# Second layer in a newly planned order: three chains woven by needed delay, feed-forward products in half steps

## The edit

`merge` is replaced by `weave`, which walks a clock of estimated microseconds: it takes the first chain, in the order given, whose next step is ready by the delays in `needs`, and if none is ready the one that is ready soonest. The last window now has three chains: the end of sample n's attention, the beginning of sample m, and the hidden products. A step of `h1`, `h2` and `last` on TensorE is cut into two (j or t = 0, 1), which still fill one bank and are drained together after the second. The first norm is cut from `hT` into `stats` (one window earlier) and `norm`, which comes first in the last window and waits for one value product less; the second norm's variance step moves to the end of `out` 1. The amount of computation is unchanged.

```diff
 ATT_FILLS = (((0, 0),), ((1, 0), (3, 384)), ((2, 0),))
 ATT_WIDTH = (512, 512, 256)
-COST = {"hT": 0.9, "proj": 2.6, "tq": 0.45, "tk": 0.45, "max": 1.3, "again": 0.45, "att": 0.9, "values": 1.1, "heads": 0.45, "turn": 0.45,
-        "out": 1.7, "xT": 0.9, "ga": 0.45, "gb": 0.25, "split": 0.0, "up": 0.96, "h1": 3.84, "h2": 3.84, "last": 3.84}
+COST = {"hT": 0.9, "proj": 2.6, "tq": 0.45, "tk": 0.45, "max": 1.6, "again": 0.45, "att": 1.2, "values": 1.1, "heads": 0.45, "turn": 0.45,
+        "out": 1.75, "xT": 0.9, "ga": 0.45, "gb": 0.25, "split": 0.0, "stats": 0.0, "norm": 0.0, "up": 0.96, "h1": 1.9, "h2": 1.9, "last": 1.9}
 
 
 class Fill:
@@ -1004,22 +1004,67 @@
         self.slot, self.nth, self.full, self.free, self.before = slot, nth, full, free, []
 
 
-def merge(lead, attention, feed):
-
-    out = attention[:lead]
-    total = [max(sum(COST[x[0]] for x in y), 1e-9) for y in (attention, feed)]
-    done = [sum(COST[x[0]] for x in out), 0.0]
-    i, j = lead, 0
-    while i < len(attention) or j < len(feed):
-        if j == len(feed) or i < len(attention) and (done[0] / total[0] <= done[1] / total[1]):
-            out.append(attention[i])
-            done[0] += COST[attention[i][0]]
-            i += 1
-        else:
-            out.append(feed[j])
-            done[1] += COST[feed[j][0]]
-            j += 1
-    return out
+def needs(step):
+
+    name, b = step[:2]
+    if name == "hT":
+        return [(("norm", b), 2.0)]
+    if name == "proj":
+        t = step[2]
+        return [(("hT", b), 2.0)] + ([(("proj", b, t - 2), 2.6)] if t >= 2 else [])
+    if name in ("tq", "tk"):
+        return [(("proj", b, step[2]), 3.2 + 0.4 * (name == "tk"))]
+    if name == "max":
+        g, j = step[2:]
+        return [(("max", b, g, j - 1), 3.0)] if j else [(("max", b, g - 1, 2), 2.0), (("tk", b, NT - 1), 1.5), (("tq", b, NT - 1), 1.5)]
+    if name == "again":
+        return [(("max", b, step[2], 2), 2.2)]
+    if name == "att":
+        g, j = step[2:]
+        return [(("att", b, g, j - 1), 2.6)] if j else [(("again", b, g), 1.4), (("att", b, g - 1, 2), 1.8)]
+    if name == "values":
+        g, j = step[2:]
+        return [(("att", b, g, j), (3.4, 4.0, 2.6)[j])] + ([(("values", b, g, j - 1), 0.0)] if j else [(("values", b, g - 1, 2), 1.4)])
+    if name == "heads":
+        return [(("values", b, step[2], 2), 1.4)]
+    if name == "turn":
+        return [(("heads", b, 2 * step[2] + 1), 1.5)]
+    if name == "out":
+        return [(("turn", b, 0), 1.3), (("turn", b, 1), 1.3)]
+    if name == "xT":
+        return [(("out", b, 1), 6.5)]
+    if name == "up":
+        half, i = step[2:]
+        return [(("xT", b), 3.5)] if i == 0 and half == 0 else [(("up", b, half, i - 2), 3.0)]
+    if name in ("h1", "h2"):
+        half, i, j = step[2:]
+        if j:
+            return []
+        if i:
+            return [((name, b, half, i - 2, 1), 1.5)]
+        return [(("up", b, half, NHID - 1), 1.8)] if name == "h1" else [(("h1", b, half, 3, 1), 1.3)]
+    if name == "last":
+        return [(("h2", b, step[2], 3, 1), 1.3)] if step[3] == 0 else []
+    return []
+
+
+def weave(clock, done, chains):
+
+    chains = [list(chain) for chain in chains if chain]
+    out = []
+
+    def ready(step):
+        return max([done.get(x, -1e9) + late for x, late in needs(step)] + [-1e9])
+
+    while any(chains):
+        heads_of_chains = [chain for chain in chains if chain]
+        now = [chain for chain in heads_of_chains if ready(chain[0]) <= clock]
+        chain = now[0] if now else min(heads_of_chains, key=lambda c: ready(c[0]))
+        step = chain.pop(0)
+        clock = max(clock, ready(step)) + COST[step[0]]
+        done[step] = clock
+        out.append(step)
+    return clock, out
 
 
 def weighted(b, g0):
@@ -1040,18 +1085,28 @@
     def there(steps):
         return [x for x in steps if 0 <= x[1] < B]
 
-    o = []
+    o, clock, done = [], 0.0, {}
+
+    def window(*chains):
+        nonlocal clock
+        clock, steps = weave(clock, done, [there(chain) for chain in chains])
+        o.extend(steps)
+
+    def hidden(b, half):
+        return [(name, b, half, i, j) for name in ("h1", "h2") for i in range(4) for j in range(2)]
+
+    def gated_units(b, half):
+        return [("up", b, half, i) for i in range(NHID)]
+
     for b in range(-2, B):
         n, m = b + 1, b + 2
-        o += merge(1, there(weighted(n, 0)), there([("split", b, 0), ("last", b - 1, 1)] + [("up", b, 0, i) for i in range(NHID)]))
-        o += merge(2, there([("heads", n, 1)] + maxima(n, 2) + [("ga", n), ("gb", b)] + maxima(n, 3)),
-                   there([(name, b, 0, i) for name in ("h1", "h2") for i in range(4)]))
-        o += merge(1, there(weighted(n, 2)), there([("split", b, 1), ("last", b, 0)] + [("up", b, 1, i) for i in range(NHID)]))
-        o += merge(2, there([("heads", n, 3), ("turn", n, 0), ("hT", m), ("turn", n, 1), ("proj", m, 0), ("out", n, 0), ("proj", m, 1), ("out", n, 1),
-                             ("tq", m, 0), ("tk", m, 0), ("proj", m, 2), ("tq", m, 1), ("tk", m, 1), ("xT", n), ("proj", m, 3), ("tq", m, 2),
-                             ("tk", m, 2), ("tq", m, 3), ("tk", m, 3)] + maxima(m, 0) + maxima(m, 1)),
-                   there([(name, b, 1, i) for name in ("h1", "h2") for i in range(4)]))
-    o += [("last", B - 1, 1)]
+        window(weighted(n, 0), [("split", b, 0)] + [("last", b - 1, 1, t) for t in range(2)] + gated_units(b, 0))
+        window([("heads", n, 1)] + maxima(n, 2) + [("ga", n), ("gb", b)] + maxima(n, 3), hidden(b, 0))
+        window([("stats", m)] + weighted(n, 2), [("split", b, 1)] + [("last", b, 0, t) for t in range(2)] + gated_units(b, 1))
+        window([("norm", m), ("heads", n, 3), ("turn", n, 0), ("turn", n, 1), ("out", n, 0), ("out", n, 1), ("xT", n)],
+               [("hT", m)] + [("proj", m, 0), ("proj", m, 1), ("tq", m, 0), ("tk", m, 0), ("proj", m, 2), ("tq", m, 1), ("tk", m, 1), ("proj", m, 3),
+                              ("tq", m, 2), ("tk", m, 2), ("tq", m, 3), ("tk", m, 3)] + maxima(m, 0) + maxima(m, 1), hidden(b, 1))
+    o += [("last", B - 1, 1, t) for t in range(2)]
     assert len(set(o)) == len(o)
     return o
...
                 name, b = step[:2]
-                if name == "hT":
+                if name == "norm":
                     if b:
                         u = fills["again", b - 1, QUADS - 1]
                         pool.wait_ge(filled[u.slot], u.full)
                         nc.gpsimd.memset(nat[:, 0:NT, :, HD:HD + 1], 0.0).then_inc(spare_zero, 1)
+                elif name == "stats":
                     power(0, b)
...
             def normalise(i, b, src, dst, ready):
-                nc.vector.tensor_scalar(vareps[:, i], meanvar[:, i, :, 1], LN_EPS, None, ALU.add).then_inc(var_ready[i], 1)
                 dve.wait_ge(rstd_ready[i], b + 1)
...
-                if name == "hT":
+                if name == "stats":
                     dve.wait_ge(x_in[b % 3], 16 * (b // 3 + 1))
                     statistics(0, x[:, b % 3], range(NT))
+                    nc.vector.tensor_scalar(vareps[:, 0], meanvar[:, 0, :, 1], LN_EPS, None, ALU.add).then_inc(var_ready[0], 1)
+                elif name == "norm":
                     if b:
-                        dve.wait_ge(pv_done, 3 * QUADS * b)
+                        dve.wait_ge(pv_done, 3 * QUADS * b - 1)
                     normalise(0, b, x[:, b % 3], xn, hn_ready)
...
                     statistics(1, x[:, b % 3], (2 * i, 2 * i + 1))
                     if i:
+                        nc.vector.tensor_scalar(vareps[:, 1], meanvar[:, 1, :, 1], LN_EPS, None, ALU.add).then_inc(var_ready[1], 1)
                         normalise(1, b, x[:, b % 3], onat, xn_ready)
...
+            def landing(step):
+                u = fills[step]
+                return room[u.slot], filled[u.slot]
...
                 def hidden(step):
-                    name, b, half, i = step
-                    here, full_sem = take(step)
-                    for j in range(2):
-                        if name == "h1":
-                            first = (a_ready, (b * 2 + half) * NHID, 1) if i + j == 0 else None
-                            ins = product(here[:, j * HALF:(j + 1) * HALF], h1T, 2 * i + j, act_a, NHID, first)
-                        else:
-                            first = (h_split, (b * 2 + half) * 8, 2) if i + j == 0 else None
-                            ins = product(here[:, j * HALF:(j + 1) * HALF], h2T, 2 * i + j, act_b, NHID, first)
-                    ins.then_inc(full_sem, 1)
+                    name, b, half, i, j = step
+                    here, full_sem = take(step) if j == 0 else landing(step[:4] + (0,))
+                    if name == "h1":
+                        first = (a_ready, (b * 2 + half) * NHID, 1) if i + j == 0 else None
+                        ins = product(here[:, j * HALF:(j + 1) * HALF], h1T, 2 * i + j, act_a, NHID, first)
+                    else:
```

(40 more changed lines are left out.)

## The program it belongs to

```python
h = _layernorm(x) * (1 + ca) + sa                 # per sample shift and scale
qkv = (h @ w_qkv).reshape(B, S, 3, 16, 16)        # B=8, S=512
Q, K, V = apply_rope(qkv[:, :, 0]), apply_rope(qkv[:, :, 1]), qkv[:, :, 2]
attn = einsum('bqhd,bkhd->bhqk', Q, K) * 16 ** -0.5
attn = softmax(where(causal, attn, -1e6))
out = einsum('bhqk,bkhd->bqhd', attn, V).reshape(B, S, 256)
x = x + ga * (out @ w_proj + b_proj)
h = _layernorm(x) * (1 + cb) + sb
h = silu(tlin(h, w1)) * tlin(h, w2)               # 256 -> 1024, ternary weights, f32
h = gelu(tlin(h, h1))                             # 1024 -> 1024
h = gelu(tlin(h, h2))                             # 1024 -> 1024
x = x + gb * tlin(h, w3)                          # 1024 -> 256
```

## Where the time went without the edit

| What | Value |
|---|---|
| Time, median of 3 runs | 2969.58 us (2963.26 to 2972.77) |
| The profiled execution's own time | 2954.33 us |
| Its span in the profile | 2952.6 us |
| TensorE matmul busy, whole span | 2413.2 us (82%) |
| VectorE, ScalarE, GpSimd busy | 1347.4, 1060.0, 300.4 us |
| Share of TensorE matmuls in the chain that ended last | 39% |
| Costliest TensorE groups, both feed-forward | 267.2 us (`h2`), 261.8 us (`h1`) |

### Profiler output for the unedited kernel

One profiled execution on the slowest core, in us unless ns is written; L12 is line 12 of the kernel. 1 busy time (PEld: TensorE's weight loads), 2 busy tenths in 40 slices (PEclk: granted clock), 3 DMA queues, 4 the chain that ended last, 5 costly groups with the idle time before them and its releaser, 6 DMA issues.

```text
span 2952.6 us, 42635 instructions
## 1 busy us (share of the span) xinstructions
PE 2413.2 (82%) x17541; PEld 1880.7 (64%) x17541; DVE 1347.4 (46%) x2536; ACT 1060.0 (36%) x1670; POOL 300.4 (10%) x503
## 2 busy tenths in 40 slices
PE   5888888888888888665669788898898888988988
PEld 3667666666666666453247666676576666766787
DVE  4445454545444544333245444444453444544444
ACT  1536262636353636221324233133332332333321
POOL 1101020202111111000101001011010000100100
PEclk9999999999999999856779989899898998998999
DMA  1000000000000000172000000000000000000000
GB/s 58 9 8 8 8 9 8 9 8 9 8 9 8 9 8 1 45 254 80 1 1 5 1 12 5 1 12 5 12 5 1 12 4 1 16 1 4 5 5 9
DMA packets 56483, 49.29 MB, mean 17 GB/s; under 512 B 12896, under 2 KB 52064, under 8 KB 56288
## 3 DMA queue, kind: packets, MB, share of 16 engines
q1 hardware_dynamic: 52064, 42.33, 4.7%
q10 hardware_dynamic: 4224, 4.19, 0.4%
HBM read 26.33 MB, written 8.39 MB: 12 GB/s over the span
## 4 chain that ended last, share of the span: by engine, by line
PE 39%; DVE 8%; ACT 6%; issue 2%; DMA 2%; POOL 1%; SPq 1%; DVEq 0%; ACTq 0%; POOLq 0%
PE b_ps L1793 19%; PE b_ps L1720 4%; PE b_ps L1684 4%; PE b_ps L1732 3%; DVE b_nat L1436 3%; ACT b_work L1569 2%; PE b_ps L1824 2%; PE b_ps L1716 2%; ACT b_work L1621 1%; PE b_ps L1748 1%; DVE b_work L1497 1%; DMA b_work<-in_L_ffn_h_w 1%; DVE b_work L1496 1%; DVE b_acts L1508 1%; PE b_ps L1704 1%
## 5 line engine op out<-in xcount | busy, mean ns | idle before, releaser
L1621 ACT ACTIVATE b_work<-b_ps,b_s 128x256 f32<-128x256 f32 x256 | 107.5, 471 | 539.6 <-PE b_ps L1793 539.6
L1793 PEld LDWEIGHTS b_ps<-b_acts,b_h2T 128*128 128x128 f32 x2048 | 255.6, 196 | 22.0 <-issue 18.0
L1793 PE MATMUL b_ps<-b_acts,b_h2T 128*128 128x256 f32 x2048 | 267.2, 290 | 2.2 <-DVE b_acts L1508 2.2
L1793 PE MATMUL b_ps<-b_acts,b_h1T 128*128 128x256 f32 x2048 | 261.8, 287 | 2.2 <-DVE b_acts L1500 1.4
L1793 PEld LDWEIGHTS b_ps<-b_acts,b_h1T 128*128 128x128 f32 x2048 | 251.9, 193 | 12.9 <-issue 7.6
L1436 DVE TENSOR_REDUCE b_nat<-b_ps 128x4 f32<-128x2048 f32 (+3 forms) x128 | 187.7, 1487 | 131.7 <-PE b_ps L1720 131.7
L713 ACT ACTIVATE a_work<-a_ring 128x512 f32<-128x512 f32 x320 | 177.4, 602 | 120.2 <-PE a_acc L913 63.1
L1507 DVE CAST b_acts<-b_work 128x512 fp32r<-128x512 f32 x128 | 54.7, 427 | 361.6 <-ACT b_work L1621 361.6
L1569 ACT ACTIVATE b_work<-b_ps 128x2048 f32<-128x2048 f32 (+1 forms) x96 | 153.2, 1596 | 85.6 <-PE b_ps L1732 85.5
L1331 POOL TENSOR_SCALAR_AFFINE_SELECT b_work<-b_work 128x512 f32<-128x512 f32 x128 | 83.3, 662 | 861.3 <-ACT b_work L1569 861.3
L820 PE MATMUL a_ring<-a_ident,a_naturals 128*128 128x128 f32 x1024 | 131.5, 278 | 42.0 <-DVE a_naturals L562 41.1
(11 more groups left out here) (232 smaller groups left out, 4354.4 us busy)
## 6 DMA issues: line engine op xcount, KB each, us to landing
b_work<-in_L_ffn_h_w SPq DMA_DIRECT2D x16, 512.0 KB, 6.1
a_xin<-in_L_attn_x SPq DMA_DIRECT2D x8, 512.0 KB, 3.9
x_mid<-a_xn ACTq DMA_DIRECT2D x8, 512.0 KB, 3.5
b_h1T<-b_work SPq DMA_DIRECT2D x8, 512.0 KB, 5.2
b_h2T<-b_work SPq DMA_DIRECT2D x8, 512.0 KB, 4.9
b_x<-x_mid SPq DMA_DIRECT2D x8, 512.0 KB, 4.0
out<-b_x SPq DMA_DIRECT2D x16, 256.0 KB, 2.1
b_work<-in_L_ffn_w_w SPq DMA_DIRECT2D x6, 512.0 KB, 5.5
```

Source lines behind the costliest of these rows:

```text
L1621: ins = nc.scalar.activation(full[nth % 2][:, j * HALF:(j + 1) * HALF], here[:, j * HALF:(j + 1) * HALF], ACT.Gelu, scale=s12[:, 2 + (name ...
L1793: ins = nc.tensor.matmul(dst, view(w[:, k, m * P:(m + 1) * P]), view(src[:, k, i]), start=(k == 0 and i == 0), stop=(k == nk - 1 and i == 1))
```

## Expected

The prediction took TensorE, running its list in order, to bound the second layer's ordered part, busy 1253.73 of 1472 us. 106 us of idle time plus 27 us of clock made 133 us less: 2837 us, range 2780 to 2920.

## On the chip

The kernel now needs 7.0% less time.

The changed kernel takes 2760.85 us (2746.97 to 2762.91) against 2966.42 us for the kernel before, a ratio of 0.930 with a 95% interval of 0.927 to 0.934.

The account below looks back on a forecast made before the run.

Parts of the forecast that it names:

- The direction and the mechanism: Second layer's ordered part: faster, chance 0.9, by winning idle TensorE time and the clock lost around it, with no work removed.
- the clock's term: TensorE in the 1472 us ordered part: fewer stalls bring the mean clock from 0.91 to 0.95, an estimated 27 us.
- The quarter: Same 32 hidden matmuls, 4.09 us before a stall, 5.31 after: work moved from half to full clock finishes a quarter sooner.
- The waits for the row maxima: TensorE waiting for VectorE's maxima, 41.2 and 25.4 us: half hidden products placed between fills take 55 of 66.6 us off.
- The wait ahead of the transposes of the first norm: TensorE ahead of `hT`: statistics a window earlier and other steps ahead of it take off 26 of 34.2 us.
- The wait ahead of turning the attention result: TensorE ahead of `turn`: 21.4 us stay, since `turn` 0 needs the bank `heads` holds until VectorE has read it.
- The rest: TensorE's other waits in the ordered part, some 96 us in the idle sum: 25 us taken off.
- The way to the other side: Last window: halves spent early, 66.6 us stay, norm ahead of `heads` lengthens `turn` wait; about 2990 us, slower 0.06.

## Review

### Why the prediction was wrong in size

The change takes off 206 us (2966 to 2761 us), and two things make it up. Over the part that was weighed, from 1480 us on, TensorE stands idle for 122 us less, and its busy time falls by 85 us because its granted clock rises from a mean of 0.91 to 0.98. The forecast was 133 us: 106 from idle time, 27 from the clock. The direction and the mechanism held; what failed is the size of the clock's term, which is 58 of the missing us. The other 16 are idle time.

- **The clock was the step that failed: 27 us forecast, 85 measured.** I took a rise to 0.95, without a reason for just that value, and a quarter of the time gained in the stretches that change level. In short stretches of the profile where the clock does not change it stands at 1.00 or at 0.50, so a mean of 0.91 means 18% of the time at the half level. That time fell from about 0.18 x 1472 = 265 us to 0.04 x 1265 = 51 us, 214 in place of 118, and each such microsecond gave 85 / 214 = 0.40 in place of 27 / 118 = 0.23. Both factors were little more than half of what came. The quarter came from one stretch, 5.31 us in place of 4.09, which I read as if all of it ran at the half level. Its mean clock is 0.73, so only about 54% of it, 2.87 us, did, and the 1.22 us lost are 0.43 of these, close to the 0.40 measured.

  That the clock is the cause is shown by a run that kept the old order and only filled its stalls with 78.1 us of transposes that nobody reads: it took 2884 us, 82 less than the kernel before, and the real matmuls of the layer took 1254.9 us, as long as in the changed kernel (1253.8 and 1262.8 in two profiles) and 80 less than in the kernel before (1334.7). The converse holds too: 25.7 us of idle stretches put into the new order cost 41 us.

- **The waits for the row maxima: 55 of 66.6 us forecast, 49 measured.** Nearly right. 17.6 us remain. With half products kept together in pairs the kernel took 2819 us and these waits were 38.3 us, so the half steps are what lets the products last to the end of the window.

- **The wait ahead of the transposes of the first norm: 26 of 34.2 us forecast, all 34.2 measured.** With the early statistics, and the small edits to the two norms that go with them, as the only change the kernel took 2914 us, 52 less. Its profile has 27 us less idle and 18 us less busy time in the layer, so even there a microsecond of stall seems to have been worth more than itself; two profiles of one kernel can differ by some 10 us of busy time.

- **The wait ahead of turning the attention result: said to stay at 21.4 us, measured 6.7.** That `turn` 0 needs the bank that `heads` holds was right, but what holds it is VectorE's queue, which in the kernel before is still busy with the up-projections. The new plan runs a half product ahead of `heads`, by which time VectorE is nearly through. With the statistics put back into that queue the wait is 27.1 us. With whole products it is 17.0, since VectorE then has to wait for the product ahead of `heads` and drain it first.

- **The rest: 25 of 96 us forecast, 24 measured.** This is right in sum, but the forecast named none of these waits, so the match is in part luck. The largest left is that of 19.4 us ahead of the transposes of the rotated q and k (18.9 before): the end of the other sample's attention now stands ahead of the rotation on VectorE. With delays added for this and for `turn` the kernel took 2759 us, the same: the wait ahead of `turn` went, this one stayed at 19.5 us from its main releaser, and the last maxima, out of products, waited longer.

- **The way to the other side** (products used up too early, the norm ahead of `heads`) was real as a mechanism: it shows with whole products and with the early statistics alone, where the wait ahead of `turn` grew to 30.2 us. Neither made a kernel slower than the one before.

Built up part by part, by medians: early statistics 52 us, half products in the old mix 82, the mix by delay 49, the third chain 22, together 205. These shares hold for this order of adding only. If the mix by delay and the third chain come first, with whole products, they bring 95 us (2914 to 2819), and the half products then 58 (2819 to 2761). So the plan and the half products each do a part of the other's work, and neither outweighs the other. Each part also contains its share of the clock, which no part can be credited with alone.

### What to carry to other kernels

Where the granted TensorE clock stands below full, price a stall at more than its length: here 123 us of removed idle time brought 81 us of faster matmuls with it, and 25.7 us of idle time put in cost 41 us. Take that price from the clock column and from stretches at a known level, not from one slowed group. If independent work is missing to put into a stall, transposes into a free bank can be worth their time, as 82 us in the old order and 38.5 us in the new one. Cutting a filler in half can be worth about as much as planning its place: 58 to 82 us here, against 71 to 95 for the plan, whichever came first leaving less to the other.

### What the runs showed of the hardware

The prediction had not thought of added work as a gain. The clock of the ordered part went from 0.90 to 0.96 with 642 transposes, and the clock of the first 190 us from 0.71 to 1.00 in the kernel that filled the new order's stalls. In the kernel before, the clock stood at 0.65 to 0.83 in the stretches of 1880 to 1920 us, where no wait was longer than 2.83 us and products ran between them: a row of short stalls went with a lower clock, not only one long stall. Its first fall there, at about 1886.5 us, came behind two waits of 0.77 us and ahead of all the longer ones; the nearest longer one before it is 1.71 us at 1875.79. So the runs show that filling stalls keeps the clock up, but not which stalls, or how many, bring it down. The Trainium skill, TensorE: Matmul & The Clock Gate, Part 1, says of the clock that a hardware monitor sets it "based on how busy the PE has been recently", between 1.2 and 2.4 GHz; the stretches at 0.50 and 1.00 agree with these two levels. By the busy times above, what the change won back from the clock is 81 us, 2.7% of 2966.
